# One phase instead of two for the two passes of an attention layer over a graph, with part of the second pass's gathers issued while the first drains

## The chip, the cores and the metric
The kernel runs on one core of a Trainium2 chip. The metric is device time in microseconds of one execution; lower is better. TensorE (PE) does matrix products and transposes, VectorE (DVE) elementwise work, scans and indices, ScalarE (ACT) activations, GpSimd (POOL) issues the indirect DMAs (gathers and scatters by a list of row numbers), SyncE (SP) issues the plain ones.

## The reference
Four graph layers over 50000 nodes and 25000 edges, each followed by a residual and a layer norm. The change touches the third, layer 2, an attention layer in which every edge counts in both directions and every node has a loop to itself:

```python
src = jnp.concatenate([s0, d0, loop])
dst = jnp.concatenate([d0, s0, loop])
proj = (x @ W).reshape(num_nodes, HEADS, OUT_DIM)
scores = leaky_relu(einsum('ehd,hd->eh', proj[src], attn_src) + einsum('ehd,hd->eh', proj[dst], attn_dst), 0.2)
exp = jnp.exp(scores - segment_max(scores, dst)[dst])
attn = exp / segment_sum(exp, dst)[dst]
out = segment_sum(proj[src] * attn[..., None], dst)
...
x = _layernorm(x + elu(out + bias))
```

## The kernel before
The program is a row of phases: isolated nodes, a sort of the edges, layers 0 and 1, layer 2 by destination (`l2d`), layer 2 by source (`l2s`), layer 3. A phase allocates its own buffers and semaphores and ends with `end_phase`: barrier of all engines, clearing of the semaphores, barrier. Each engine has its own straight list of instructions within a phase and waits for others by semaphores alone.

Layer 2 needs every node's sum over edges that arrive (sorted by destination) and over edges that leave (sorted by source). The first pass walks the edges by destination and leaves partial results in a table `big` (50000 rows of 528 floats); the second walks them by source, takes a node's partial result up from `big`, finishes it and writes it back. A pass has n = 49 chunks of CH = 512 edges, each in TPC = 4 parts of 128. Buffers have RING = 8 slots.

For a chunk, SP loads the edge records (`Slots.load`, three DMAs). VectorE makes row numbers of them (`Slots.index`, which ends by raising `ready`). GpSimd gathers the row of each edge's far node from `row` (`other`, four indirect DMAs) and that of its own node (`own`, four more; in the first pass from `row`, in the second from `big`). TensorE, ScalarE and VectorE make scores and run segmented scans (`drop`, `den`, `num`, each carried from chunk to chunk); VectorE and ScalarE finish a node's row in the slot of `own`, and GpSimd scatters it to `big` (four indirect DMAs).

`run_chunks(eng, n, ring, lags, body)` writes this out for each engine: in step i the body gets chunk i - lag for each lag, the first 16 steps and the last six written out, those between as a loop of eight steps a turn, four turns. VectorE has in step i the index of chunk i (IDX, lag 0), scores of i - 2 (SC), scans of i - 3 (SEG), rows of i - 4 (ROW) and the norm of i - 5 (FIN). GpSimd has the gathers of chunk i and the scatter of chunk i - 5. So the last five steps of a pass (49 to 53) have scatters and no gathers, and its first five gathers and no scatters. Within a step VectorE has `L1964` (top, waits for TensorE's rows), `L1970` (scores, waits for the gathers), the scans (`L1148`), then the index (`L1104` to `L1117`), then `y` (`L2034`), on which TensorE waits for the next step.

Of the kernel before, what the change touches and what calls it, by code (L numbers as in the profile page):

```python
# [5 lines left out]
I32 = mybir.dt.int32  # L6
# [80 lines left out]
def hold(eng, w):  # L87


    eng.sem_inc(w["held"], 1)  # L90
# [963 lines left out]
class Slots:  # L1054
# [5 lines left out]
    def __init__(self, P, nc, g, w, table, width, n, backwards):  # L1060
        self.nc, self.g, self.w, self.table, self.width, self.n, self.back = nc, g, w, table, width, n, backwards
        R = self.RING
        self.rec = P.sb("rec", [128, R, TPC, width], I32)
        self.near = P.sb("near", [128, R, 2, TPC], I32)
        self.same = P.sb("same", [128, R, 2, TPC], BF16)

        self.inner = P.sb("inner", [128, R, TPC])
        self.row = P.sb("row", [128, R, TPC])
        self.to = P.sb("to", [128, R, TPC], I32)
        self.of = P.sb("of", [128, R, 2, TPC], I32)  # L1070
        self.landed = P.sems("rec_landed", R)
        self.ready = P.sem("idx_ready")
# [665 lines left out]
def build_layer2(nc, g, w, T, A, by_src):  # L1738

    n = g.ED // CH  # L1740

    width = BIG - BIG_P if by_src else BIG
    at_p = width - (BIG - BIG_P)
    at_x, at_d = at_p + D, at_p + 2 * D
    own_table = T.big.rearrange("n (k c) -> (n k) c", k=2) if by_src else T.row2
    into = T.big.rearrange("n (k c) -> (n k) c", k=2) if by_src else T.big
    halves = T.row2.rearrange("n (k c) -> (n k) c", k=2)
    HALF = ROW2 // 2
    IDX, SC, SEG, ROW, FIN = 0, 2, 3, 4, 5
    with ExitStack() as ctx:  # L1750
        P = Phase(nc, ctx, "l2s" if by_src else "l2d")
        S = Slots(P, nc, g, w, T.rec_s if by_src else T.rec_d[:, 0:2], 2, n, False)
        R = S.RING
        other = P.sb("other", [128, R, TPC, HALF])
        own = P.sb("own", [128, R, TPC, width])
        landing = own[:, :, :, :] if by_src else own[:, :, :, BIG - ROW2:BIG]
# [28 lines left out]
        pe_ = {k: P.sem("pe_" + k) for k in ("step", "value", "rows")}  # L1785
        ac_ = {k: P.sem("ac_" + k) for k in ("spread", "exp", "share", "elu", "rstd", "out", "log")}
        ve_ = {k: P.sem("ve_" + k) for k in ("score", "drop", "num", "top", "z", "y", "stats", "shift")}
        gathered, scattered = P.sems("gathered", R), P.sems("scattered", R)
        with nc.Block() as block:
            @block.sync  # L1790
            def _(sp):
                def step(cs):
                    c = cs[0]
                    start = S.start(sp, c)
                    if c.slot_used():
                        sp.wait_ge(scattered[c.slot], c.landed(64, 1))
                    hold(sp, w)
                    S.load(sp, c, start)
                run_chunks(sp, n, R, [IDX], step)

            @block.gpsimd
            def _(pool):
# [4 lines left out]
                if not by_src:  # L1807
                    nc.gpsimd.memset(own[:, :, :, D:BIG - ROW2], 0.0)
# [13 lines left out]
                bound2 = pool.to_reg(2 * g.N - 1)  # L1822
                bound = bound2 if by_src else pool.to_reg(g.N - 1)

                def step(cs):
                    c = cs[0]
                    if c is not None:
                        pool.wait_ge(S.ready, c.count())
                        hold(pool, w)
                        S.gather(pool, c, 0, other, halves, bound2, gathered)  # L1830
                        S.gather(pool, c, 1, landing, own_table, bound, gathered)
                    c = cs[1]
                    if c is not None:
                        pool.wait_ge(ac_["out"], c.count())
                        hold(pool, w)
                        S.scatter(pool, c, own, into, bound, scattered)
                run_chunks(pool, n, R, [IDX, FIN], step)
                for s in range(R):
                    pool.wait_ge(scattered[s], 64 * turns(n, s, R))

            @block.tensor
            def _(pe):
                mm = nc.tensor.matmul
                pe.wait_ge(made, 1)

                def step(cs):
                    sc, row = cs
                    if row is not None:
                        k = row.slot % 2
                        pe.wait_ge(ve_["num"], row.count())  # L1850

                        if row.has(1):
                            pe.wait_ge(ve_["y"], row.count(1))
                        for t in range(TPC):
                            ts = slice(t * TILE, (t + 1) * TILE)
                            mm(over_rows[:, t, :], over[:, k, ts], pick[:, :], start=True, stop=True)  # L1856
                            mm(den_rows[:, t, :], den[:, k, ts], pick[:, :], start=True, stop=True)
                            last = nc.tensor.transpose(ps_num[:, ts], num[:, k, ts], w["ident"][:, :])
                        last.then_inc(pe_["rows"], 1)
                    if sc is not None:  # L1860
                        k = sc.slot % 2
                        pe.wait_ge(gathered[sc.slot], sc.landed(128))

                        if sc.has(2):
                            pe.wait_ge(ve_["num"], sc.count(2))
                        for t in range(TPC):
                            last = nc.tensor.transpose(ps_value[k][:, t * TILE:(t + 1) * TILE], other[:, sc.slot, t, ROW2_P:ROW2_X],
                                                       w["ident"][:, :])
                        last.then_inc(pe_["value"], 1)
                        pe.wait_ge(ac_["spread"], sc.count())  # L1870

                        if sc.has(2):
                            pe.wait_ge(ve_["drop"], sc.count(2))
                        for t in range(TPC):
                            ts = slice(t * TILE, (t + 1) * TILE)
                            mm(ps_step[k][:, ts], spread_score[:, k, t, :], differ[:, :], start=True, stop=False)
                            if t > 0 or sc.has(1):
                                before = spread_score[:, k, t - 1, :] if t > 0 else spread_score[:, 1 - k, TPC - 1, :]
                                mm(ps_step[k][:, t * TILE:t * TILE + 1], before, carried[:, :], start=False, stop=False)
                            last = mm(ps_step[k][:, ts], S.same[:, sc.slot, 1, t:t + 1].to_broadcast([128, 128]),  # L1880
                                      w["identb"][:, :], start=False, stop=True)
                        last.then_inc(pe_["step"], 1)
                run_chunks(pe, n, R, [SC, ROW], step)

            @block.scalar
            def _(act):
# [3 lines left out]
                def step(cs):  # L1890
                    sc, seg, row, fin = cs
                    if row is not None:
                        act.wait_ge(ve_["top"], row.count())
                        ac(share[:, :, :, :], share[:, :, :, :], ACT.Exp).then_inc(ac_["share"], 1)
                    if sc is not None:
                        act.wait_ge(ve_["score"], sc.count())

                        if sc.has(2):
                            act.wait_ge(pe_["step"], sc.count(1))
                        ac(spread_score[:, sc.slot % 2].rearrange("p t (h d) -> p t h d", h=4),  # L1900
                           score[:, sc.slot % 4].unsqueeze(3).to_broadcast([128, TPC, 4, 32]), ACT.Copy)\
                            .then_inc(ac_["spread"], 1)
                    if seg is not None:
                        k = seg.slot % 2
                        act.wait_ge(ve_["drop"], seg.count())

                        if seg.has(2):
                            act.wait_ge(pe_["rows"], seg.count(2))
                        ac(under[:, :], drop[:, k, :], ACT.Relu, scale=-1.0)
                        ac(over[:, k, :], drop[:, k, :], ACT.Relu)  # L1910
                        act.drain()

                        if seg.has(1):
                            act.wait_ge(ve_["num"], seg.count(1))
                        ac(ps_keep[:, :], under[:, :], ACT.Exp, scale=-1.0)
                        ac(fresh_w[:, :], over[:, k, :], ACT.Exp, scale=-1.0).then_inc(ac_["exp"], 1)
# [551 lines left out]
```

## Time and profile before
| | |
|---|---|
| median of 3 runs | 5343.49 us (5322.61, 5343.49, 5350.77) |
| profiled execution, its own time | 5333.0 us |
| its span, first to last instruction | 5331.3 us |
| busy share: PE, DVE, ACT, POOL | 70%, 69%, 52%, 65% |
| mean granted TensorE clock | 0.752 |
| layer 2, first pass | 2838.0 to 3650.6 us |
| layer 2, second pass | 3662.7 to 4467.8 us |
| layer 3 | 4479.6 to the end |

Times in rows are microseconds from the span's start; "mean ns" are nanoseconds. An idle time in brackets is that of the engine just before the instruction, with what ended it; "issue" means that it waited for nothing that the profile shows. Matmul ends and spans on POOL are modelled and rough; a POOL row of an indirect DMA is the time in which GpSimd issues it, not that of the transfer.

### The profile page before, as it was taken

The page shows a single profiled execution, that of the slowest core. Times are in us where ns is not written, and L with a number is a line of the kernel's source. Part 1 is how long each engine was busy: PE and PEld are TensorE (multiplying, and loading weights), DVE is VectorE, ACT ScalarE, POOL GpSimd, SP SyncE. Part 2 cuts the span into 40 slices and gives each one's busy share as a digit, 9 for nine tenths or more (in the row PEclk, how much of TensorE's full clock was granted, in tenths as well). Part 3 has the DMA queues.
Part 4 walks back from the last instruction along what each step waited for, and adds up shares of the span by engine and source line. Part 5 has one row for each costly group of instructions (what it writes and reads, how often), then busy time and mean ns, then how long its engine had stood idle before and what let it go on. Part 6 is the DMA issues. An engine that isn't in the chain of part 4 may idle for free. (4 is left out here: it accounts for less than half of the span.)

```text
span 5331.3 us, 76348 instructions
## 1 busy us (share of the span) xinstructions
PE 3745.1 (70%) x15842; PEld 2520.4 (47%) x15842; DVE 3700.4 (69%) x13360; ACT 2759.5 (52%) x7455; POOL 3463.3 (65%) x3400
## 2 busy tenths in 40 slices
PE   2999877777769989577884555553555554888886
PEld 2777513444424434255663555553555553444443
DVE  3988797666658888555553777774777774777776
ACT  2999704666646667455552333332444443555554
POOL 3655273666646666477776777775777775677775
PEclk9999889999978899777765555555555555888888
DMA  5999881333368888433332444332333332222221
GB/s 82 348 343 342 284 205 51 89 85 91 82 180 227 218 224 221 114 81 93 91 80 64 111 106 109 105 106 71 81 80 81 80 81 48 46 51 49 50 49 34
DMA packets 1091492, 657.14 MB, mean 123 GB/s; under 512 B 561356, under 2 KB 966628, under 8 KB 1091225
## 3 DMA queue, kind: packets, MB, share of 16 engines
q1 hardware_dynamic: 884032, 361.07, 27.3%
q0 software_dynamic: 131712, 265.79, 17.3%
q10 hardware_dynamic: 75501, 27.80, 2.3%
q14 instruction: 192, 1.57, 0.1%
q8 instruction: 55, 0.90, 0.1%
HBM read 297.61 MB, written 385.47 MB: 128 GB/s over the span
## 5 line engine op out<-in xcount | busy, mean ns | idle before, releaser
L907 PE MATMUL sort_look<-sort_running,sort_oh_row 128*128 128x391 f32 x784 | 386.9, 578 | 4.6 <-ACT sort_junk_a L949 1.8
L1132 POOL DMA_INDIRECT l_xd<-y,l_of x196 | 241.5, 1232 | 216.0 <-DVEq L1118 171.2
L542 POOL DMA_INDIRECT iso_xs<-x,w_ends x196 | 198.7, 1014 | 245.5 <-issue 130.2
L864 POOL DMA_INDIRECT rec_d<-sort_out_d,sort_at x196 | 206.6, 1054 | 217.0 <-DVEq L1049 171.1
L939 ACT ACTIVATE sort_running<-sort_run 128x391 f32<-128x391 f32 x390 | 172.4, 494 | 229.1 <-PE sort_run L898 228.3
L1856 PE MATMUL l2s_ps_cols<-l2s_pick,l2s_over 128*128 128x4 f32 x392 | 90.4, 301 | 278.2 <-DVE l2s_y L2039 275.9
L1856 PE MATMUL l2d_ps_cols<-l2d_pick,l2d_over 128*128 128x4 f32 x392 | 90.4, 301 | 273.2 <-DVE l2d_y L2039 271.0
L980 DVE TENSOR_SCALAR sort_oh_quot<-sort_iota_q,sort_quot 128x391 bf16<-128x391 f16 x784 | 273.4, 349 | 0.0
L1138 POOL DMA_INDIRECT x<-l_out,l_to x196 | 211.8, 1081 | 88.6 <-issue 57.9
L1138 POOL DMA_INDIRECT row<-l_out,l_to x196 | 214.5, 1094 | 80.4 <-issue 54.5
L1132 POOL DMA_INDIRECT l_xs<-big,l_of x196 | 198.3, 1012 | 105.1 <-issue 55.5
L1132 POOL DMA_INDIRECT l_xs<-x,l_of x196 | 206.1, 1051 | 89.9 <-issue 58.3
L907 PEld LDWEIGHTS sort_look<-sort_running,sort_oh_row 128*128 128x128 f32 x784 | 217.4, 321 | 89.5 <-issue 79.3
L1138 POOL DMA_INDIRECT big<-l2d_own,l2d_to x196 | 198.3, 1012 | 82.4 <-issue 56.7
L1138 POOL DMA_INDIRECT big<-l_out,l_to x196 | 195.0, 995 | 85.8 <-issue 57.6
L1138 POOL DMA_INDIRECT big<-l2s_own,l2s_to x196 | 195.1, 995 | 84.3 <-issue 58.5
L1544 ACT ACTIVATE l_out<-l_y,l_shift,l_rstd 128x128 f32<-128x128 f32 x588 | 240.9, 481 | 15.7 <-DVE l_shift L1537 14.7
L1856 PEld LDWEIGHTS l2s_ps_cols<-l2s_pick,l2s_over 128*128 128x128 f32 x392 | 110.3, 342 | 286.1 <-issue 259.6
L1132 POOL DMA_INDIRECT l2d_other<-row,l2d_of x196 | 198.1, 1011 | 73.0 <-issue 58.0
L1132 POOL DMA_INDIRECT l2s_other<-row,l2s_of x196 | 198.0, 1010 | 70.3 <-issue 58.9
L1856 PEld LDWEIGHTS l2d_ps_cols<-l2d_pick,l2d_over 128*128 128x128 f32 x392 | 110.3, 342 | 281.2 <-issue 256.1
L864 POOL DMA_INDIRECT rec_s<-sort_out_d,sort_at x196 | 199.0, 1015 | 65.5 <-issue 65.2
(473 smaller groups left out, 14137.0 us busy)
## 6 DMA issues: line engine op xcount, KB each, us to landing
big<-iso_row SPq DMA_DIRECT2D x98, 528.0 KB
big<-l_f_y SPq DMA_DIRECT2D x96, 528.0 KB
l_f_row<-big SPq DMA_DIRECT2D x48, 1024.0 KB
row<-iso_row SPq DMA_DIRECT2D x98, 272.0 KB, 8.3
row<-sort_blank ACTq DMA_DIRECT2D x24, 1088.0 KB
iso_x_in<-x SPq DMA_DIRECT2D x98, 256.0 KB
x<-iso_x SPq DMA_DIRECT2D x98, 256.0 KB
y<-iso_y SPq DMA_DIRECT2D x98, 256.0 KB
```

The lines of the kernel that those rows point to most:

```text
L542: pool.indirect_dma_start(xs[:, s, t, :], None, T.x, bass.IndirectOffsetOnAxis(ap=T.ends[:, 1, e * TPC + t:e * TPC + t + 1], axis=0), boun ...
L864: pool.indirect_dma_start(table, bass.IndirectOffsetOnAxis(ap=at[:, c.slot, i, t:t + 1], axis=0), out_d[:, c.slot, t, lo:hi], None, bounds ...
L907: mm(here[k], oh_row[:, gr.slot, k, t:GE:GT], running[:, c.slot % 2, k, :], start=True, stop=False)
L939: last = ac(running[:, (c.slot + 1) % 2, k, :], ps_run[k][:, 0:NQ], ACT.Copy)
L980: last = v.tensor_scalar(oh_quot[:, s, k, :], iota_q[0:LE, :], cols(quot[:, k, :], c), None, ALU.is_equal)
L1132: pool.indirect_dma_start(out[:, c.slot, t, :], None, table, bass.IndirectOffsetOnAxis(ap=self.of[:, c.slot, which, t:t + 1], axis=0), bou ...
L1138: pool.indirect_dma_start(table, bass.IndirectOffsetOnAxis(ap=self.to[:, c.slot, t:t + 1], axis=0), rows[:, c.slot, t, :], None, bounds_ch ...
L1544: last = nc.scalar.activation(out[:, t, :], y[:, t, :], ACT.Identity, bias=shift[:, t:t + 1], scale=rstd[:, t:t + 1])
L1856: mm(over_rows[:, t, :], over[:, k, ts], pick[:, :], start=True, stop=True)
```

## The change
Both passes stand in one phase. A class `Pass` holds what each has of its own (records, indices, `other`, semaphores; tiles `l_d_...` and `l_s_...`), while `own` and all work tiles are shared (`l_own`, ...). Each engine has the first pass's list and behind it the second's, with no barrier between. In the first pass's last five steps VectorE also makes the indices of the second pass's chunks 0 to 4, and GpSimd gathers their far rows behind each scatter. Then GpSimd waits until all scatters of the first pass have landed, and gathers the own rows of chunks 0 to 4 from `big`. From there the second pass goes on as before. `own` is 528 columns wide in both passes, and its columns from D to BIG_P are cleared once at the start.

```diff
+class Pass:
+    def __init__(self, P, nc, g, w, T, n, own, by_src):
+        tag = "s_" if by_src else "d_"
+        halves = T.big.rearrange("n (k c) -> (n k) c", k=2)
+        self.by_src = by_src
+        self.S = Slots(P, nc, g, w, T.rec_s if by_src else T.rec_d[:, 0:2], 2, n, False, tag)
+        R = self.S.RING
+        self.own_table, self.into = (halves, halves) if by_src else (T.row2, T.big)
+        self.landing = own[:, :, :, BIG_P:BIG] if by_src else own[:, :, :, BIG - ROW2:BIG]
+        self.rows = own[:, :, :, 0:BIG_P] if by_src else own[:, :, :, :]
+        self.other = P.sb(tag + "other", [128, R, TPC, ROW2 // 2])
...
+        def ahead(fin):
+            i = fin.i - (n - FIN)
+            return Chunk(i, i, 0, R)
+
+        def fetched_ahead(c):
+            return isinstance(c.i, int) and c.i < FIN
...
             @block.sync
...
+                load(to_dst)
+                load(to_src)
...
             @block.gpsimd
...
-                if not by_src:
-                    nc.gpsimd.memset(own[:, :, :, D:BIG - ROW2], 0.0)
+                nc.gpsimd.memset(own[:, :, :, D:BIG_P], 0.0)
...
+                def step(cs):
+                    c, fin = cs
                     if c is not None:
-                        pool.wait_ge(S.ready, c.count())
-                        hold(pool, w)
-                        S.gather(pool, c, 0, other, halves, bound2, gathered)
-                        S.gather(pool, c, 1, landing, own_table, bound, gathered)
-                    c = cs[1]
-                    if c is not None:
-                        pool.wait_ge(ac_["out"], c.count())
-                        hold(pool, w)
-                        S.scatter(pool, c, own, into, bound, scattered)
+                        fetch_other(to_dst, c)
+                        fetch_own(to_dst, c, bound)
+                    if fin is not None:
+                        leave(to_dst, fin, bound)
+                        if c is None:
+                            fetch_other(to_src, ahead(fin))
+                run_chunks(pool, n, R, [IDX, FIN], step)
+
+                for s in range(R):
+                    pool.wait_ge(to_dst.scattered[s], 64 * turns(n, s, R))
+                for i in range(FIN):
+                    fetch_own(to_src, Chunk(i, i, 0, R), bound2)
+
+                def step(cs):
+                    c, fin = cs
+                    if c is not None and not fetched_ahead(c):
+                        fetch_other(to_src, c)
+                        fetch_own(to_src, c, bound2)
+                    if fin is not None:
+                        leave(to_src, fin, bound2)
                 run_chunks(pool, n, R, [IDX, FIN], step)
...
             @block.vector
...
-                    if idx is not None:
-                        S.index(dve, idx, other_scale=2, own_scale=2 if by_src else 1, own_plus=by_src, to_scale=2 if by_src else 1)
+                        if idx is not None and not (by_src and fetched_ahead(idx)):
+                            index(L, idx)
+                        if idx is None and fin is not None and not by_src:
+                            index(to_src, ahead(fin))
...
+                passing(to_dst)
+                passing(to_src)
```

What GpSimd has from the last gathers of the first pass on, before (`l2d` and `l2s` are the two phases; `x24` are the scatters of chunks 43 to 48):

```order
L1132 DMA l2d_other<-row,l2d_of 128x136 x4
L1132 DMA l2d_own<-row,l2d_of 128x272 x4
L1138 DMA big<-l2d_own,l2d_to 50000x528 x24
L1789 UNCONDITIONAL_BRANCH
L117 ISA
L1801 UNCONDITIONAL_BRANCH
L1803 MEMSET l2s_zeros 128x512
```

And in the change, from the first scatters without gathers of their own pass on, to the first scatter of the second pass:

```order
L1138 DMA big<-l_own,l_d_to 50000x528 x8
L1132 DMA l_s_other<-row,l_s_of 128x136 x4
L1138 DMA big<-l_own,l_d_to 50000x528 x4
...
L1132 DMA l_s_other<-row,l_s_of 128x136 x4
L1132 DMA l_own<-big,l_s_of 128x264 x20
L1132 DMA l_s_other<-row,l_s_of 128x136 x4
L1132 DMA l_own<-big,l_s_of 128x264 x4
L1138 DMA big<-l_own,l_s_to 100000x264 x4
```

Five sets of far gathers have moved ahead, each behind a set of scatters; the five sets of own gathers stand in one run of 20.

On VectorE, the first pass's step 49 (the first without an index of its own) between the last scan and the statistics, before:

```order
L1148 SCALAR_TENSOR_TENSOR l2d_num<-l2d_ps_keep,l2d_num,l2d_weighted 128x512
L2034 SCALAR_TENSOR_TENSOR l2d_y<-l2d_own 128x512
L2037 SCALAR_TENSOR_TENSOR l2d_joint<-l2d_own 128x16
L2039 SCALAR_TENSOR_TENSOR l2d_y<-l2d_ps_num,l2d_y 128x512
L2041 SCALAR_TENSOR_TENSOR l2d_joint<-l2d_top,l2d_joint 128x16
```

and in the change, the end of the index and what follows it there:

```order
L1115 TENSOR_SCALAR l_s_same<-l_s_same 128x4
L1117 SCALAR_TENSOR_TENSOR l_s_to<-l_s_inner,l_s_row 128x4
L2097 SCALAR_TENSOR_TENSOR l_y<-l_own 128x512
L2100 SCALAR_TENSOR_TENSOR l_joint<-l_own 128x16
L2102 SCALAR_TENSOR_TENSOR l_y<-l_ps_num,l_y 128x512
```

An index (eight small operations) stands ahead of `y` in each of these steps, and is gone from the second pass's first five. VectorE has 3923 rows before and 3921 in the change.

## Rows read from the trace of the kernel before

**Rows 1.** Busy time by window, layer 2: first pass, second pass (steady stretches).

```profile
core 0: us, PE busy (x) PEld busy (x) DVE busy (x) ACT busy (x) POOL busy (x), PEclk, DMA share, GB/s
2916.00:3587.00 671.00, 371.05 (x1852) 347.32 (x1852) 496.91 (x1696) 246.12 (x593) 512.28 (x509) 0.50 0.40 108
3738.00:4402.00 664.00, 371.04 (x1853) 347.28 (x1852) 487.39 (x1652) 315.67 (x765) 509.01 (x508) 0.50 0.33 80
```

**Rows 2.** VectorE's waits, first pass, 2916 to 3587: in total, times, longest.

```profile
DVE l2d_top L1964 <- PE l2d_ps_num L1858: 115.3, 42, 3.4
...
DVE l2d_share L1966 <- issue: 6.4, 4, 2.0
```

**Rows 3.** Gathers of far rows by tile: ns min/median/max, first and last start.

```profile
L1132 POOL DMA_INDIRECT l2d_other<-row,l2d_of x196: 992/999/1054, 2845.3 to 3590.8; - x196
...
L1132 POOL DMA_INDIRECT l2s_other<-row,l2s_of x196: 992/999/1065, 3667.6 to 4406.1; - x196
```

**Rows 4.** Timeline of GpSimd, 3600 to 3760: start, duration, instruction, idle before.

```profile
3602.53 0.98 POOL L1138 DMA_INDIRECT big<-l2d_own,l2d_to  x1 [0.30 <-issue]
...
3613.05 0.98 POOL L1138 DMA_INDIRECT big<-l2d_own,l2d_to  x1 [5.69 <-ACT l2d_own L1920]
...
3627.05 0.98 POOL L1138 DMA_INDIRECT big<-l2d_own,l2d_to  x1 [9.17 <-ACT l2d_own L1920]
...
3637.72 0.98 POOL L1138 DMA_INDIRECT big<-l2d_own,l2d_to  x1 [5.83 <-ACT l2d_own L1920]
...
3645.76 0.98 POOL L1138 DMA_INDIRECT big<-l2d_own,l2d_to  x1 [3.19 <-ACT l2d_own L1920]
...
3662.68 0.52 POOL L1803 MEMSET l2s_zeros<- 128x512 f32 x1 [12.07 <-POOLq L118]
...
3667.63 1.05 POOL L1132 DMA_INDIRECT l2s_other<-row,l2s_of  x1 [2.75 <-DVEq L1118]
...
3672.90 0.99 POOL L1132 DMA_INDIRECT l2s_own<-big,l2s_of  x1 [0.30 <-issue]
...
3676.82 1.00 POOL L1132 DMA_INDIRECT l2s_own<-big,l2s_of  x1 [0.30 <-issue]
...
3727.84 0.99 POOL L1132 DMA_INDIRECT l2s_other<-row,l2s_of  x1 [5.41 <-DVEq L1118]
...
3738.25 1.02 POOL L1138 DMA_INDIRECT big<-l2s_own,l2s_to  x1 [0.30 <-issue]
...
3743.45 1.04 POOL L1132 DMA_INDIRECT l2s_other<-row,l2s_of  x1 [0.30 <-issue]
...
3753.93 1.02 POOL L1138 DMA_INDIRECT big<-l2s_own,l2s_to  x1 [0.30 <-issue]
```

**Rows 5.** Timeline of VectorE, 3598 to 3718.

```profile
3598.59 1.28 DVE L1148 TENSOR_TENSOR_SCAN l2d_num<-l2d_ps_keep,l2d_num,l2d_weighted 128x512 f32<-128x512 f32 x1
3599.96 0.73 DVE L2034 SCALAR_TENSOR_TENSOR l2d_y<-l2d_own 128x512 f32<-128x512 f32 x1
...
3679.68 0.18 DVE L1970 TENSOR_TENSOR l2s_raw<-l2s_other,l2s_own 128x16 f32<-128x16 f32 x1 [11.40 <-DMA l2s_own<-big,l2s_of]
...
3690.13 0.18 DVE L1970 TENSOR_TENSOR l2s_raw<-l2s_other,l2s_own 128x16 f32<-128x16 f32 x1 [8.34 <-DMA l2s_own<-big,l2s_of]
...
3701.88 0.17 DVE L1964 TENSOR_TENSOR l2s_top<-l2s_ps_cols,l2s_score 128x16 f32<-128x16 f32 x1 [3.52 <-PE l2s_ps_num L1858]
...
3709.46 1.28 DVE L1148 TENSOR_TENSOR_SCAN l2s_num<-l2s_ps_keep,l2s_num,l2s_weighted 128x512 f32<-128x512 f32 x1
...
3711.64 0.69 DVE L2034 SCALAR_TENSOR_TENSOR l2s_y<-l2s_ps_z,l2s_own 128x512 f32<-128x512 f32 x1 [0.17 <-issue]
...
3717.46 0.17 DVE L1964 TENSOR_TENSOR l2s_top<-l2s_ps_cols,l2s_score 128x16 f32<-128x16 f32 x1 [2.95 <-PE l2s_ps_num L1858]
```

**Rows 6.** Busy time by window, layer 3: the steady 700 us, and one stretch of it.

```profile
4550.00:5250.00 700.00, 590.52 (x2439) 321.94 (x2437) 529.49 (x1780) 393.54 (x825) 513.15 (x512) 0.89 0.25 49
...
4750.00:4850.00 100.00, 83.54 (x336) 45.76 (x334) 73.01 (x246) 54.17 (x114) 75.30 (x76) 0.85 0.25 51
```

**Rows 7.** Timeline of GpSimd at the start of layer 2.

```profile
2838.63 3.51 POOL L1808 MEMSET l2d_own<- 128x4096 f32 x1
```

More of the change, by code:

```diff
@@ L1735, in build_layer1, with build_layer2 @@
         end_phase(nc, P)
-def build_layer2(nc, g, w, T, A, by_src):
-    n = g.ED // CH
[L1742 to L1748, printed above, removed]
+class Pass:
[9 more added lines that the diff above has]
+        self.other = P.sb(tag + "other", [128, R, TPC, ROW2 // 2])
+        self.pe_ = {k: P.sem(tag + "pe_" + k) for k in ("step", "value", "rows")}
+        self.ac_ = {k: P.sem(tag + "ac_" + k) for k in ("spread", "exp", "share", "elu", "rstd", "out", "log")}
+        self.ve_ = {k: P.sem(tag + "ve_" + k) for k in ("score", "drop", "num", "top", "z", "y", "stats", "shift")}
+        self.gathered, self.scattered = P.sems(tag + "gathered", R), P.sems(tag + "scattered", R)
+def build_layer2(nc, g, w, T, A):
+    n = g.ED // CH
+    at_p, at_x, at_d = BIG_P, BIG_P + D, BIG_P + 2 * D
+    table = T.row2.rearrange("n (k c) -> (n k) c", k=2)
     IDX, SC, SEG, ROW, FIN = 0, 2, 3, 4, 5
     with ExitStack() as ctx:
[L1751 to L1756, printed above, removed]
+        P = Phase(nc, ctx, "l2")
+        R = Slots.RING
+        own = P.sb("own", [128, R, TPC, BIG])
+        to_dst, to_src = (Pass(P, nc, g, w, T, n, own, by_src) for by_src in (False, True))
         raw = P.sb("raw", [128, TPC, 8])
@@ L1784, in build_layer2 @@
         made = P.sem("made")
[L1785 to L1788, printed above, removed]
+        def ahead(fin):
[3 more added lines that the diff above has]
+            return isinstance(c.i, int) and c.i < FIN
         with nc.Block() as block:
@@ L1791, in _, with load @@
             def _(sp):
[L1792 to L1799, printed above, removed]
+                def load(L):
+                    S = L.S
+                    def step(cs):
+                        c = cs[0]
+                        start = S.start(sp, c)
+                        if c.slot_used():
+                            sp.wait_ge(L.scattered[c.slot], c.landed(64, 1))
+                        hold(sp, w)
+                        S.load(sp, c, start)
+                    run_chunks(sp, n, R, [IDX], step)
+                load(to_dst)
+                load(to_src)
             @block.gpsimd
@@ L1844, in _ @@
                 pe.wait_ge(made, 1)
[L1846 to L1882, printed above, removed]
@@ L1948, in _ @@
+                passing(to_dst)
+                passing(to_src)
             @block.vector
```

360 lines of the change are left out of this document (206 added, 154 removed).

## The prediction, made before the changed kernel had run
> **What bounds the kernel now.** I start with the busy time by window inside layer 2. In the steady stretch of either pass GpSimd is the busiest engine, VectorE is close behind (497 and 487 us), TensorE is about half busy at a granted clock of 0.50 throughout [rows 1]. A busy share does not say who leads, so I go to GpSimd's timeline. In the second pass one round of 12 indirect DMAs (four scatters, four gathers of far rows, four of own rows) runs from 3738.25 to 3753.93, 15.68 us, with only 0.30 us between two of them: nothing is waited for [rows 4]. GpSimd's list of DMAs is the pace there. VectorE comes next: a chunk takes it 15.5 us (3701.88 to 3717.46 is 15.58) [rows 5]. In the first pass VectorE also stands still at L1966 four times, 6.4 us in all, with no engine that it waits for [rows 2]. Its price shows in the gathers of far rows: 49 chunks take from 2845.3 to 3590.8, 745.5 us, in the first pass and from 3667.6 to 4406.1, 738.5 us, in the second [rows 3]. The first pass is 7.0 us longer.
>
> The change leaves the rounds alone, so what matters is the seam. The reader should see three stretches in the GpSimd rows. First the drain: the scatters of chunks 44 to 48 start at 3602.53, 3613.05, 3627.05, 3637.72 and 3645.76, and in four of the five cases GpSimd had waited 3 to 9 us for ScalarE's rows. Then 12.07 us of nothing (last transfer landing, barrier, clearing, barrier). Then the filling: far rows of chunk 0 from 3667.63, its own rows from 3672.90, and the first scatter of the second pass only at 3738.25 [rows 4]. VectorE's rows show the filling from the other side: it can start chunk 0 at 3679.68, when the own rows have landed, and chunk 1 at 3690.13, again waiting for them [rows 5].
>
> **The drain, with fetches in it.** Each of five drain steps gets four more gathers on GpSimd, behind the step's scatter, and one more index calculation on VectorE. A set of four gathers takes 5.25 us (3667.63 to 3672.90; 5.22 once it is running), four scatters 5.2 us (3738.25 to 3743.45) [rows 4]. The index costs VectorE the difference between a step with it and one without: from the start of the `num` scan to the `y` operation 3709.46 to 3711.64 is 2.18 us with, 3598.59 to 3599.96 is 1.37 us without, so 0.8 us [rows 5]. It lies between `num` and `y`, and TensorE waits for `y`, so it is on the drain's chain; each step is late by 0.8 us more than the one before. GpSimd then goes:
> scatter 44 from 3602.5, far rows 0 until 3612.9; scatter 45 from 3613.9 (3613.05 + 0.8), far rows 1 until 3624.2; scatter 46 from 3628.7, far rows 2 until 3639.0; scatter 47 from 3640.2, far rows 3 until 3650.5; scatter 48 could start at 3645.8 + 3.2 = 3649.0 but GpSimd is free only at 3650.5, so until 3655.7; far rows 4 until 3660.9.
> Most of the 26 us of gathers lies in the old waits; what it costs is 5 us on the last scatter, and far rows 4, 5.2 us, behind it. The eight record loads on SP's queue go out early and wait for nobody.
>
> **The seam.** The barrier, the clearing and GpSimd's setup between the passes go; in their place stands a wait for all scatters. Behind that wait are the own rows of chunks 0 to 4, and all compute engines wait for those. How long the last scatter takes to land is not in a row. From below it is nothing beyond its issue; from above it is the whole 12.07 us of the old gap [rows 4]. The nearest row is a gather: its last part starts at 3676.82 and VectorE goes on at 3679.68, 2.86 us later [rows 4, 5]. Since 5.2 us of far rows 4 lie in front of the wait, I take nothing; if it took the whole gap, the own rows would start at 3655.4 + 12.1 = 3667.4 and be 6.5 us later.
> So own rows of chunk 0 start at 3660.9 instead of 3672.90: **12.0 us** earlier.
>
> **The filling.** Before, chunk 1's rows came 10.45 us after chunk 0's (3679.68 to 3690.13 [rows 5]), since far and own rows alternated. Now only own rows are left, 5.2 us a chunk: another **5.2 us**. Chunk 0 starts at about 3667.7 and chunk 1 at 3672.9. From there VectorE's own chain leads: 11.75 us to the next step (3701.88) and 15.58 to the one after (3717.46) [rows 5]; own rows of chunks 2 and 3 land at about 3678 and 3683 and so are there in time (3684.7, 3699.4). The index of chunk 4 no longer stands in a step: **0.8 us**. That of chunk 3 gives nothing, because VectorE waited 3.52 us for TensorE right behind it. GpSimd waits for the index of chunk 5, as before (5.41 us at 3727.84 [rows 4]), and this wait ends 18.0 us earlier. Behind it GpSimd has the list it had: two sets of gathers, then the first scatter, at 3720.2 instead of 3738.25. The ratio of GpSimd's 15.68 to VectorE's 15.5 is unchanged, so the rest of the pass, its drain and layer 3 just move.
>
> Against it stands the larger clearing of the shared buffer once at the start, 4352 instead of 4096 columns: 3.51 us x 256/4096 = 0.2 us [rows 7].
> **Sum:** 12.0 + 5.2 + 0.8 - 0.2 = 17.8 us saved.
>
> The profiled execution took 5333.0 us (span 5331.3), so 5315 by its own time. The median of the runs shown is 5343.5, 10.5 higher, within their spread of 28 us; from it the sum gives 5325.7. I forecast the middle, **5320 us**. A measurement of this kernel tells about 0.5%, 27 us, from no change; the saving is two thirds of that.
>
> **Code placement.** VectorE's stall at L1966 comes once in about eight chunks, which is once a turn of the loop, only in the first pass's loop [rows 2]; its price is the 7.0 us of [rows 3]. What moves is small: in the order of VectorE's instructions the first loop stands where it did and the second two rows earlier (the index rows that the drain gains are those that the filling loses, and two branches are gone). I take the stalls as they are, and keep both ends: 7.0 us gained if the first pass loses them, 7.0 us lost if the second pass gets them.
> The Trainium skill, "Runtime: NRT & Kernel Launch", section "Instruction fetch mechanics", says that a taken branch whose target is not in the small window already fetched makes the engine wait for a fetch. By that rule any loop as long as these should stall at each turn, in both passes, and the change would keep both as they are; this trace agrees in the first pass (6.4 us at four places) and not in the second. By the rule alone the sum stays at 17.8; by the rule applied to a second loop that had been lucky it would be 10.8.
>
> **Rivals.**
> 1. *The second pass's loop gets the stalls.* For it: the same code shape has them in the first pass [rows 2]; against it: two rows of shift. Time 5320 + 7 = 5327.
> 2. *The first pass's loop loses them.* The same evidence, other sign: 5320 - 7 = 5313.
> 3. *The seam gives less.* The landing of the last scatter, or a slower chain of five index calculations, takes up to 6.5 us, or chunk 1 waits for the compute chain rather than its rows and the 5.2 us are not had: 5325 to 5327.
> 4. *It ends slower.* The place is layer 3, by TensorE's clock. Layer 3 is TensorE's (590 of 700 us busy) at a mean granted clock of 0.89, and a stretch at 0.85 has 336 matmuls in 100 us, where the mean is 2439/7 = 348: the work goes with the clock [rows 6]. The clock comes up from 0.50 after layer 2 [rows 1]; when and how far it rises could depend on what ran before. Layer 3 is about 850 us: a mean clock lower by 2.1% (0.87) eats the 18 us, one lower by 5.3% (0.84) makes the kernel slower by over 0.5%, and 0.80 throughout would give about 5320 + 96 = 5416. Against it: layer 2 ends in the same way, with the same pace, the same idle TensorE behind it and the same gap. The same in reverse, 0.94, gives 5275.
> 5. *The change does nothing*, since the waits merely move: it would need VectorE's chain to start where it does now, at 3690. The rows speak against it, as it waits for own rows both times [rows 5]. 5338.
>
> **How the numbers follow.** Forecast as summed 0.63; rival 1 0.10; rival 2 0.07; rival 3 0.10; rival 4 0.03 and its reverse 0.03; rival 5 0.04. The range reaches from the lowest run less the largest mechanical gain (5322.6 - 24.8 = 5298) to the highest run less the smallest (5350.8 - 17.8 + 6.5 + 7.0 = 5346), which takes in all but rival 4. Since the saving itself stands at 18 us and medians of three move by about 10, a fifth of the forecast's share falls beyond 27 us: 0.13, with half of rival 2 and the reverse of 4 about 0.20. Slower by over 0.5% is rival 4 alone and a little spread, 0.04. The rest, 0.76, is within 0.5%.
>
> **What would show it.** In the changed kernel's trace: far rows of the second pass on GpSimd between the last scatters; the last scatter 5 us later against the far rows' start, 20 own gathers in one run right behind it with no gap; VectorE's chunk 0 about 12 us and chunk 1 about 17 us earlier; GpSimd's wait for the index of chunk 5 still there, longer (about 22 us), and the first scatter of the second pass 18 us earlier; then rounds of 15.68 us. I am wrong if a gap of several us stands ahead of the own gathers, if the rounds grow, if stalls stand in the second loop, or if layer 3 has another clock.

## The result, and the profile after

| | before | changed |
|---|---|---|
| median of all runs | 5332.7 us (22 runs, 5321.2 to 5350.8) | 5322.0 us (22 runs, 5296.9 to 5334.7) |
| ratio to before, 95% interval | | 0.9979 (0.9970 to 0.9988) |
| span of the profiled execution | 5331.3 us | 5322.5 us |
| layer 2 in it, memset of `own` to last scatter | 1628.2 us | 1611.9 us |
| layer 3 in it, the rest up to its last row | 851.6 us | 855.7 us |

The kernel is faster by 11 us (6 to 16 by the interval). Two later sets of runs of the same changed kernel gave 5309.3 us (0.9961, 0.9947 to 0.9974, 9 runs) and 5315.2 us (0.9964, 0.9950 to 0.9977, 5 runs), by the ratio 21 and 19 us. Such sets of whole runs can't be compared to a few us, since a run's time goes with the TensorE clock that it was granted: in 22 runs of the kernel before, the correlation of time and mean granted clock is -0.77, some 26 us for 0.01. The changed kernel's runs had 0.7514 on average in the first set and 0.7539 in the second, which by that slope is some 6 of the 13 us between the two medians. Inside layer 2 the traces are far steadier than whole runs: in the nine traces of this study, whose kernels share all code ahead of layer 2, its memset starts anywhere from 2829.6 to 2847.3, and layer 3, whose code nobody touched, took 843 to 857 us; its shortest (843.2) had a mean granted clock of 0.87, its two longest (855.7 and 857.3) 0.85. So from here on times inside layer 2 are counted from that memset, 2838.63 before ([rows 7]) and 2841.75 in the changed kernel; an instruction that stands 3.1 us later than before has not moved.

The steady stretches of the changed kernel, as in [rows 1] (columns: window and length, then busy us and count of each engine, TensorE's granted clock, DMA share, GB/s):

```profile
core 0: us, PE busy (x) PEld busy (x) DVE busy (x) ACT busy (x) POOL busy (x), PEclk, DMA share, GB/s
2920.00:3590.00 670.00, 370.38 (x1848) 346.81 (x1848) 495.15 (x1693) 245.46 (x591) 511.86 (x508) 0.50 0.40 108
3724.00:4388.00 664.00, 370.60 (x1850) 346.85 (x1850) 488.70 (x1651) 315.30 (x764) 508.73 (x508) 0.50 0.32 80
```

Hardly anything in them has changed. The tiles of gathered and scattered rows (ns min/median/max, first and last start), against [rows 3]:

```profile
L1132 POOL DMA_INDIRECT l_d_other<-row,l_d_of x196: 992/999/1054, 2848.7 to 3594.2; - x196
L1132 POOL DMA_INDIRECT l_s_other<-row,l_s_of x196: 991/1000/1060, 3611.2 to 4392.6; - x196
L1138 POOL DMA_INDIRECT big<-l_own,l_s_to x196: 978/987/1025, 3723.8 to 4453.7; - x196
```

The first pass's far gathers take 745.5 us, as before. The second pass's begin 17.0 us behind the last of the first pass (76.8 before), but end only 16.7 us earlier, counted from the memset (1567.5 before, 1550.8 now). The seam on GpSimd, against [rows 4]:

```profile
3606.00 0.98 POOL L1138 DMA_INDIRECT big<-l_own,l_d_to  x1 [0.30 <-issue]
3611.15 1.05 POOL L1132 DMA_INDIRECT l_s_other<-row,l_s_of  x1 [0.31 <-issue]
...
3617.34 1.02 POOL L1138 DMA_INDIRECT big<-l_own,l_d_to  x1 [1.23 <-ACT l_own L1972]
...
3632.24 1.02 POOL L1138 DMA_INDIRECT big<-l_own,l_d_to  x1 [4.28 <-ACT l_own L1972]
...
3643.82 1.02 POOL L1138 DMA_INDIRECT big<-l_own,l_d_to  x1 [0.95 <-ACT l_own L1972]
...
3654.29 1.02 POOL L1138 DMA_INDIRECT big<-l_own,l_d_to  x1 [0.30 <-issue]
...
3659.49 1.04 POOL L1132 DMA_INDIRECT l_s_other<-row,l_s_of  x1 [0.31 <-issue]
...
3664.75 1.00 POOL L1132 DMA_INDIRECT l_own<-big,l_s_of  x1 [0.30 <-issue]
...
3713.40 0.99 POOL L1132 DMA_INDIRECT l_s_other<-row,l_s_of  x1 [22.90 <-DVEq L1118]
...
3723.79 1.02 POOL L1138 DMA_INDIRECT big<-l_own,l_s_to  x1 [0.30 <-issue]
...
3729.00 1.05 POOL L1132 DMA_INDIRECT l_s_other<-row,l_s_of  x1 [0.30 <-issue]
...
3739.48 1.02 POOL L1138 DMA_INDIRECT big<-l_own,l_s_to  x1 [0.30 <-issue]
```

The reader is to see that far rows lie in the old waits of the drain, that no gap stands between the last far row and the first own row (3664.75), and that the one long idle time left, 22.90 us, is a wait for VectorE's index of chunk 5. VectorE in the same place, against [rows 5]:

```profile
3671.56 0.18 DVE L2031 TENSOR_TENSOR l_raw<-l_s_other,l_own 128x16 f32<-128x16 f32 x1 [20.58 <-DMA l_own<-big,l_s_of]
3676.79 0.18 DVE L2031 TENSOR_TENSOR l_raw<-l_s_other,l_own 128x16 f32<-128x16 f32 x1 [4.45 <-DMA l_own<-big,l_s_of]
3688.53 0.17 DVE L2025 TENSOR_TENSOR l_top<-l_ps_cols,l_score 128x16 f32<-128x16 f32 x1 [4.30 <-PE l_ps_num L1905]
```

Chunk 0's rows land 11.2 us earlier (3679.68 - 3671.56 + 3.1), chunk 1's 16.5 us. At the first scatter of the second pass 17.6 us are saved, at the last far gather 16.7, at the end of layer 2 16.3. The profiled span fell by 8.8 us only, since layer 2 began 3.1 us later and layer 3 was 4.1 us longer.

### The profile page after: what moved, and what is told of

The parts are those of the page before. It is cut to its first block and busy times, and to the rows that moved or that the text cites. A ratio compares the mean times of both kernels' runs of the same rounds, so it can differ in the third digit from the quotient of the medians.

```text
span 5322.5 us, 76294 instructions
## 1 busy us (share of the span) xinstructions
PE 3754.3 (71%) x15842; PEld 2521.9 (47%) x15842; DVE 3701.7 (70%) x13360; ACT 2760.3 (52%) x7454; POOL 3467.3 (65%) x3391
## 5 line engine op out<-in xcount | busy, mean ns | idle before, releaser
L1903 PE MATMUL l_ps_cols<-l_pick,l_over 128*128 128x4 f32 x784 | 180.7, 301 | 551.9 <-DVE l_y L2102 547.5
L1903 PEld LDWEIGHTS l_ps_cols<-l_pick,l_over 128*128 128x128 f32 x784 | 220.5, 341 | 567.9 <-issue 517.1
L1923 PE MATMUL l_ps_step<-l_differ,l_spread_score 128*128 128x128 f32 x784 | 295.7, 481 | 123.1 <-ACT l_spread_score L1952 123.1
L1923 PEld LDWEIGHTS l_ps_step<-l_differ,l_spread_score 128*128 128x128 f32 x784 | 197.1, 312 | 162.5 <-ACT l_spread_score L1952 162.3
L1132 POOL DMA_INDIRECT l_s_other<-row,l_s_of x196 | 198.3, 1012 | 83.0 <-issue 59.8
L1138 POOL DMA_INDIRECT big<-l_own,l_s_to x196 | 195.2, 996 | 84.7 <-issue 58.5
L142 ACT ACTIVATE l_rstd<-l_mv,w_eps 128x4 f32<-128x4 f32 x196 | 58.3, 297 | 365.3 <-DVE l_mv L136 343.5
L1132 POOL DMA_INDIRECT l_d_other<-row,l_d_of x196 | 198.0, 1010 | 72.6 <-issue 58.0
```

The source lines that it names most:

```text
L142: nc.scalar.activation(rstd, mv, ACT.Ln, bias=eps[:, 0:1])
L1132: pool.indirect_dma_start(out[:, c.slot, t, :], None, table, bass.IndirectOffsetOnAxis(ap=self.of[:, c.slot, which, t:t + 1], axis=0), bou ...
L1138: pool.indirect_dma_start(table, bass.IndirectOffsetOnAxis(ap=self.to[:, c.slot, t:t + 1], axis=0), rows[:, c.slot, t, :], None, bounds_ch ...
```

## The experiments

Layer 2 of every kernel cut into six stretches, in us: from the memset to the first scatter, to the first pass's last scatter, to the second pass's first own gather (seam), to its first scatter (filling), to its last gather of far rows, and to its last scatter (drain). The last column is their sum, but for rounding:

| kernel | start | pass 1 | seam | filling | pass 2 | drain | layer 2 |
|---|---|---|---|---|---|---|---|
| before | 77.2 | 733.8 | 23.3 | 65.3 | 667.9 | 60.7 | 1628.2 |
| changed | 77.4 | 739.1 | 6.5 | 59.0 | 668.8 | 61.1 | 1611.9 |
| far rows behind the wait | 77.5 | 737.0 | 8.9 | 64.3 | 668.2 | 61.1 | 1617.0 |
| index at the step's end | 79.9 | 731.1 | 6.6 | 62.3 | 668.2 | 52.8 | 1600.9 |
| indices 5 to 7 early | 77.4 | 739.5 | 6.6 | 47.5 | 677.3 | 60.7 | 1608.9 |
| padded loops | 79.7 | 735.0 | 6.6 | 59.1 | 675.1 | 61.1 | 1616.6 |
| indices early and late | 69.5 | 739.0 | 6.6 | 47.5 | 680.0 | 53.2 | 1595.7 |

**The changed kernel again, twice.** No edit. The first was to tell whether layer 3's 4.1 us belong to the change.

> The changed kernel once more, with another profile. Theory A (the seam saves what the first trace shows, 16.5 us in layer 2, and the rest of the program is the same): layer 2 from its first gather to its last scatter takes 1605 us again, against 1621.5 before; layer 3 takes 851 to 856 us as either profile had it, without a system. Theory B (layer 3 pays a part back, because its code stands elsewhere): layer 3 again 856 us, 4 us more than before, and the medians 11 us apart rather than 16.

Layer 2 was 1612.0 us again and layer 3 850.5 us. The second repeat, run beside the last two experiments:

> The changed kernel once more, beside the other two on one chip. If the seam's 16.3 us of layer 2 are all there is: layer 2 takes 1612.0 us from its first memset to its last scatter for the third time, layer 3 lies in 843 to 856 us like that of all kernels so far, and the ratio lies between the 0.9979 and the 0.9961 of the two comparisons made, near 0.997.

Layer 2 1612.2 us, layer 3 846.8 us. Three traces of one kernel give layer 3 846.8 to 855.7 us, with before's 851.6 in the middle: layer 3's extra in the profiled pair is scatter, not an effect of the change. Its mean granted clock was 0.85 in the trace with 855.7 us and 0.86 in the other two.

**Far rows behind the wait.** One phase and one wait, but nothing of the second pass fetched during the drain; its indices 0 to 4 are still made there.

```diff
-                        if c is None:
-                            fetch_other(to_src, ahead(fin))
...
                 for i in range(FIN):
+                    fetch_other(to_src, Chunk(i, i, 0, R))
                     fetch_own(to_src, Chunk(i, i, 0, R), bound2)
```

> One part of the change undone: one phase and the indices made in the drain, but far rows of chunks 0 to 4 gathered only behind the wait for all scatters, in turn with their own rows. If landing takes about 3 us (the nearest row, 2.86): last scatter about 3.3 us earlier than in the changed kernel (no far gathers in the drain), a gap of about 2 us ahead of the first far gather, chunk 0 about 3 us earlier or later than 3665 on the old scale against 3668 with the far rows ahead, chunk 1 10.4 us behind chunk 0, so 2 to 3 us more in all than the changed kernel: the barrier is then worth most of the gain and the fetch ahead little. If landing took the larger part of the old 12 us gap: a gap of 8 us or more, and 8 to 10 us more than the changed kernel.

5320.2 us, 0.9976 (0.9964 to 0.9987, 12 runs). GpSimd at the seam:

```profile
3652.54 0.98 POOL L1138 DMA_INDIRECT big<-l_own,l_d_to  x1 [0.30 <-issue]
3656.14 1.05 POOL L1132 DMA_INDIRECT l_s_other<-row,l_s_of  x1 [2.61 <-DMA big<-l_own,l_d_to]
```

The last scatter lands 2.61 us behind its issue; of the old 12.07 us the other 9.5 were the boundary of two phases. The 4.95 us from the memset to the first far gather (3662.68 to 3667.63 in [rows 4]), setup and a wait for the first index, have gone with it. VectorE then gets its chunks 10.45 us apart, as before the change:

```profile
3668.14 0.17 DVE L2030 TENSOR_TENSOR l_raw<-l_s_other,l_own 128x16 f32<-128x16 f32 x1 [20.73 <-DMA l_own<-big,l_s_of]
3678.59 0.17 DVE L2030 TENSOR_TENSOR l_raw<-l_s_other,l_own 128x16 f32<-128x16 f32 x1 [9.67 <-DMA l_own<-big,l_s_of]
```

By layer 2, one phase with one wait is worth 11.3 us (1628.2 to 1617.0), the fetches in the drain 5.0 us more. The seam alone is 14.4 us shorter; 3.2 us of that go back in the first pass (733.8 to 737.0), nearly all in its drain, whose steps carry the indices.

**Index at the step's end.** Takes the index off the way from `num` to `y`, in the whole of both passes.

```diff
-                        if idx is not None and not (by_src and fetched_ahead(idx)):
-                            index(L, idx)
-                        if idx is None and fin is not None and not by_src:
-                            index(to_src, ahead(fin))
                         dve.drain()
                         if row is not None:
...
                             ln_aggregate(nc, stats, mv, TPC).then_inc(ve_["stats"], 1)
+                        if idx is not None and not (by_src and fetched_ahead(idx)):
+                            index(L, idx)
+                        if idx is None and fin is not None and not by_src:
+                            index(to_src, ahead(fin))
```

> The changed kernel with the index moved in every step of VectorE from between num and y to the step's end, where it waits 2.9 us for TensorE anyway. Theory A (GpSimd's list of 12 DMAs is the pace, VectorE's stalls at the first loop reach it only because VectorE has no slack): rounds stay at 15.68 us in the second pass, the first pass loses its 7 us over the second, in all 5 to 9 us faster than the changed kernel, and the drain's steps are no longer later by 0.8 us each. Theory B (the index is not on VectorE's chain): nothing changes, the two passes stay 7 us apart.

5296.6 us, 0.9936 (0.9922 to 0.9950, 5 runs). As long as VectorE waits for no gathers, its step is now 14.7 us (15.58 in [rows 5]):

```profile
3743.39 0.17 DVE L2025 TENSOR_TENSOR l_top<-l_ps_cols,l_score 128x16 f32<-128x16 f32 x1 [2.23 <-PE l_ps_num L1905]
...
3758.10 0.17 DVE L2025 TENSOR_TENSOR l_top<-l_ps_cols,l_score 128x16 f32<-128x16 f32 x1 [2.23 <-PE l_ps_num L1905]
```

and in the second pass, 3730 to 4390 (total us, times, longest), it comes to wait for gathers, which it never does there in the changed kernel:

```profile
DVE l_top L2025 <- PE l_ps_num L1905: 84.6, 39, 2.2
DVE l_raw L2031 <- DMA l_own<-big,l_s_of: 27.4, 31, 1.0
```

Yet the far gathers of both passes run out in the same time (746.3 us against 745.5 in the first, 668.2 against 668.8 from the first scatter in the second): in the steady stretches GpSimd goes from DMA to DMA with 0.30 us between, so its list alone is the pace. The expectation had the first pass lose its 7 us over the second; it did not. GpSimd's waits for VectorE's index in its loop (three in the changed kernel, 3.4 us beyond the usual 0.30 each) are gone, but 2.6 us came back in the filling, where the indices come later, and 1.5 us in DMAs that take longer to issue (last section). The gain is in the two drains. From last far gather to last scatter it is 57.7 us instead of 64.0 in the first pass and 52.8 instead of 61.1 in the second. VectorE is at the heels of the gathers when they run out: it takes up the last chunk's scores 1.9 us behind the end of the issue of its last own gather, and 10.1 us behind it in the changed kernel. The second filling gives 3.3 us back (59.0 to 62.3), as the index of chunk 5 comes later. The edit moves code as well, and both of VectorE's loops have a stall at their top now (first and second loop, below); with VectorE ahead of GpSimd it costs the passes nothing that can be seen.

```profile
DVE l_top L2025 <- issue: 11.8, 3, 4.1
DVE l_top L2025 <- issue: 10.0, 3, 3.4
```

What follows: in the steady part a faster VectorE buys nothing; at a drain it does, since only VectorE's arrears are left there.

**Indices 5 to 7 early.** VectorE computes them before it enters the second pass's loop, so GpSimd doesn't wait for them in the filling (`indexed_ahead(c)` is true of chunks 0 to 7).

```diff
-                        if idx is not None and not (by_src and fetched_ahead(idx)):
+                        if idx is not None and not (by_src and indexed_ahead(idx)):
                             index(L, idx)
...
                 passing(to_dst)
+                for i in range(FIN, R):
+                    dve.drain()
+                    index(to_src, Chunk(i, i, 0, R))
                 passing(to_src)
```

> The changed kernel with the indices of chunks 5 to 7 of the second pass made while VectorE waits for chunk 0's own rows. GpSimd's wait of 22.9 us for chunk 5's index goes; it then waits for ScalarE's first result and sends the first scatter about 12 us earlier. Theory A (GpSimd's list sets the pass): the pass ends 8 to 10 us earlier. Theory C (VectorE's own chain of steps sets it, GpSimd is held by the index of each step): GpSimd's head start is lost in waits for indices within a few rounds, and the pass ends only 2 to 3 us earlier, for the three indices that left the chain.

5312.0 us, 0.9964 (0.9948 to 0.9979, 8 runs), no faster than the changed kernel's repeats. GpSimd:

```profile
3708.49 1.02 POOL L1138 DMA_INDIRECT big<-l_own,l_s_to  x1 [11.37 <-ACT l_own L1991]
...
3754.25 1.04 POOL L1132 DMA_INDIRECT l_s_other<-row,l_s_of  x1 [9.49 <-DVEq L1118]
```

The first scatter comes 11 us earlier, and three rounds on GpSimd stands 9.49 us for chunk 8's index. The filling gains 11.5 us and the pass gives 8.5 back; layer 2 keeps 3.0, near the three indices (3 x 0.8 = 2.4) that VectorE no longer computes inside its steps. If GpSimd's list were the pace alone, the head start would have stayed. The index of chunk 8 is made in VectorE's step 8, so GpSimd can't get ahead of VectorE's chain of steps by more than the indices made early.

**Padded loops.** 64 instructions that do nothing stand on VectorE ahead of the first loop, so that both loops lie elsewhere.

```diff
+                for _ in range(64):
+                    dve.drain()
                 passing(to_dst)
```

> The changed kernel with 64 drains put on VectorE ahead of the first pass, which do nothing but move both of its loops by 64 instructions. Theory (the 2 us stall at each turn of the first loop depends on where the loop's code stands): the stall of 7.0 us in four turns changes by several us, or the second loop's 1.8 us grows. Rival (it depends on the length of the loop's body only, 40 small operations more in the first pass): 7.0 and 1.8 us as before, and layer 2 longer only by the drains themselves, under 1 us.

5330.7 us, 0.9999 (0.9986 to 1.0013, 10 runs): no gain is left in the program's time. VectorE's stalls (waits for no engine: total, times, longest). In the changed kernel, first loop and second:

```profile
DVE l_share L2027 <- issue: 7.0, 4, 2.3
...
DVE l_share L2027 <- issue: 1.8, 4, 0.5
```

In the padded one, first loop and second:

```profile
DVE l_share L2028 <- issue: 0.9, 4, 0.2
...
DVE l_top L2025 <- issue: 15.9, 3, 5.3
```

The second loop has a long step once a turn (here 4134.82 - 4116.94 = 17.88 us):

```profile
4116.94 0.17 DVE L2025 TENSOR_TENSOR l_top<-l_ps_cols,l_score 128x16 f32<-128x16 f32 x1 [2.94 <-PE l_ps_num L1905]
...
4134.82 0.18 DVE L2025 TENSOR_TENSOR l_top<-l_ps_cols,l_score 128x16 f32<-128x16 f32 x1 [5.29 <-issue]
```

The stall at the turn moved from the first loop into the second. The first pass became 4.1 us shorter (739.1 to 735.0), the second 6.3 longer, and the start 2.3 longer: layer 2 is 4.6 us longer in all. Layer 3, too, has a longer stall a turn there (first row) than the unpadded kernel beside it (second):

```profile
DVE l_shift L1537 <- issue: 16.1, 3, 5.4
```

```profile
DVE l_shift L1537 <- issue: 10.2, 6, 3.5
```

Layer 3 is 10.5 us longer in the padded trace (857.3 against 846.8), with 5.9 us of it in that stall, and its granted clock was lower as well (0.85 against 0.86, the column ahead of the last two; padded first):

```profile
4477.00:5334.00 857.00, 673.15 (x2744) 369.90 (x2744) 598.85 (x2008) 445.63 (x932) 590.43 (x593) 0.85 0.23 46
```

```profile
4467.00:5313.00 846.00, 669.33 (x2744) 368.18 (x2744) 598.78 (x2008) 445.25 (x932) 588.98 (x592) 0.86 0.24 47
```

Layer 2's 4.6 us are shown to come from the padding. Of the rest of the 15.5 us between the two medians (5315.2 and 5330.7), how much is placement and how much the clock is not separated, and only one amount of padding was run.

**Indices early and late.** The index at the step's end, and those of chunks 0 to 7 of each pass ahead of its loop (`index_ahead(dve, index, to_dst, 0)` before `passing(to_dst)`, `index_ahead(dve, index, to_src, FIN)` before `passing(to_src)`).

> The changed kernel with the index at the end of VectorE's step (as in the second experiment) and with the indices of all chunks 0 to 7 of each pass made ahead of chunk 0 (for the first pass while VectorE waits for the first gathers, for the second behind its drain). If GpSimd's list is the pace once VectorE has slack, its waits of 5.8 and 4.9 us in the first filling and of 26.1 us in the second go, and return in part as a wait for the index of chunk 8: layer 2 another 5 to 9 us shorter than the 1600.9 us of the second experiment, the program 30 to 36 us faster than before the change. If the loss is given back as in the third experiment, layer 2 stays at 1599 to 1601 us.

5293.5 us, 0.9923 (0.9909 to 0.9937, 5 runs), the fastest median here, 41 us under the kernel before by the ratio and 37 by the medians of the same set; from the index at the step's end alone (0.9936) the intervals don't part it. Layer 2 is 5.1 us shorter than there, at the lower end of the 5 to 9 expected. GpSimd waits once in each pass for chunk 8's index:

```profile
2951.96 1.04 POOL L1132 DMA_INDIRECT l_d_other<-row,l_d_of  x1 [8.29 <-DVEq L1118]
...
3748.85 1.05 POOL L1132 DMA_INDIRECT l_s_other<-row,l_s_of  x1 [12.11 <-DVEq L1118]
```

so most of both head starts is given back again, although VectorE's step is 14.7 us against GpSimd's 15.7 here. What is left against the changed kernel is the two drains, 57.8 against 64.0 us and 53.2 against 61.1, and 1.7 us of the 7.9 by which the first scatter comes earlier (69.5 against 77.4).

## Why the prediction held, and where a step did not

- **The number.** 5320 us forecast and 5322.0 measured is nearer than the reasoning earned. The middle took the kernel before at about 5338 us, and it came to 5332.7 in 22 runs; the saving of the medians came to 11 us and not 18. The two misses cancel, and that is luck. What can be judged is layer 2, where 16.3 us stand against 17.8.
- **The drain with fetches in it.** Scatters 45 to 48 start at 3617.34, 3632.24, 3643.82, 3654.29; less 3.1 us that is 3614.2, 3629.1, 3640.7, 3651.2 against 3613.9, 3628.7, 3640.2, 3650.5. The cost of an index in a drain step, 0.8 us, and of a set of gathers, 5.2 us, were right to 0.2 us a step.
- **The seam.** Own rows of chunk 0 at 3661.6 by before's clock, predicted 3660.9: 11.3 us saved (forecast 12.0). The landing that I took as nothing was 2.61 us and lay under the 5.2 us of far rows; the far-rows-behind-the-wait kernel shows it bare.
- **The filling.** Chunk 1 follows chunk 0 by 5.23 us instead of 10.45. The wait for chunk 5's index is 22.90 us (about 22), and the first scatter came 17.6 us earlier (18.0). Right; the sum of 17.8 stood at 17.6 there.
- **"The rest of the pass, its drain and layer 3 just move": missed by 1.3 us in layer 2.** 0.9 us of the gain went in the pass and 0.4 in the drain. 0.6 us of the 0.9 are two gathers on GpSimd, 0.61 and 0.62 us behind the DMA ahead of them instead of 0.30, each about ten us behind one of VectorE's 0.4 us stalls at L2027; that the one makes the other is likely and not shown. Yet Rival 1 did not come in the unpadded kernel: the second loop's short waits for nothing changed their place rather than grew. Before, in 3738 to 4402, VectorE had 6.7 us of them besides those at `y`, of which

```profile
DVE l2s_score L1979 <- issue: 2.1, 8, 0.4
DVE l2s_num L1148 <- issue: 1.7, 4, 0.4
DVE l2s_share L2007 <- issue: 1.6, 5, 0.3
```

  and in the change 2.8 us, of which 1.8 at L2027. The prediction took the second loop as free of stalls, having read the four long ones alone. The padded kernel shows the rival in full: layer 2 is then only 11.7 us better than before (4.6 us worse than the changed kernel), and the program's time is no better at all. I had given code placement ends of plus and minus 7 us; the padded kernel's ratio lies 0.0035 from the repeat beside it (0.9964 to 0.9999), about 19 us. My bounds left out that placement acts on layer 3's loop and on the first pass too, and that the clock's scatter lies on top.
- **"VectorE's stall at L1966 ... its price is the 7.0 us": wrong in size.** The 7.0 us between the passes have two parts, and the trace of before already held both. The stalls reach GpSimd as three waits for VectorE's index, 3.8 us beyond the usual 0.30 each:

```profile
POOL l2d_other L1132 <- DVEq L1118: 4.7, 3, 2.0
```

  The other part is on GpSimd's side: seven of the first pass's indirect DMAs took 1.4 us to issue instead of 1.0, 2.9 us in all (eight and 3.4 us in the changed kernel), and none of the second pass's. Taking the stall from the first loop by padding (7.0 to 0.9 us) shortened that pass's far gathers by 3.4 us (745.5 to 742.1), half of the 7.0.
- **"GpSimd's list of DMAs is the pace there": half right.** The early indices show that a head start of GpSimd is lost again, so VectorE's chain sets the time of the first chunks; the index at the step's end shows that a faster VectorE doesn't shorten the pass, so GpSimd's list sets the rest. The two run within 0.2 us a round (15.68 and 15.5). The seam's gain was kept because both engines start earlier by nearly the same amount.
- **Rival 4**, layer 3 at another clock, did not come as an effect of the change: its steady stretch is at 0.88 (0.89 before, [rows 6]), and its length, 846.8 to 855.7 us, holds before's. But the same clock is at work from run to run, with or without the change, as the section on the result shows.

```profile
4537.00:5237.00 700.00, 589.77 (x2427) 323.79 (x2426) 525.12 (x1764) 389.83 (x817) 511.62 (x511) 0.88 0.23 49
```

The saving of the whole program, 11, 21 and 19 us in three sets of runs, lies around layer 2's 16.3. The first and the others differ by more than chance would often give (0.9979 against 0.9961 and 0.9964, intervals that hardly touch). The granted clock of the runs accounts for a part; why it was lower in the first set, and the rest, stay open.

## What to carry to other kernels

Between two phases look at what the last transfer, the barrier, the clearing and the refilling cost one by one, and fetch across the seam whatever does not depend on the phase before; the fetches fit into the waits of the drain. A head start of one engine is lost at the next thing that it needs from the other: what counts is work taken off both, or work that moves out of the chain that is left when the transfers run out. A gain of a third of a percent is of the size of what a loop's place and the granted clock do, so try it with a little padding and judge it by the stretch that it touches.

## What the runs showed of the hardware

- **Code placement** has a price on VectorE of about 2 us a turn or of nearly none, by where the loop lies: the changed kernel's long stalls were 2.1 to 2.3 us in the first loop and at most 0.5 us in the second; with 64 instructions of padding they were at most 0.4 and 5.3 us, and the 5.3 us made the step 2.2 us longer (17.9 against 15.7), because VectorE waits there for TensorE anyway. The Trainium skill, "Runtime: NRT & Kernel Launch", section "Instruction fetch mechanics", says that a taken branch to a target outside the pages already fetched must wait for the fetch. The runs agree in kind, since only placement was changed; that this stall is such a fetch no row here shows.
- **The issue of an indirect DMA is lengthened where it starts under a `y` that reads both inputs from SBUF.** SBUF is the core's working memory, PSUM the one that TensorE writes its results to. GpSimd and, below it, VectorE in the changed kernel's first pass:

```profile
3587.18 0.98 POOL L1138 DMA_INDIRECT big<-l_own,l_d_to  x1 [0.30 <-issue]
3588.46 1.43 POOL L1138 DMA_INDIRECT big<-l_own,l_d_to  x1 [0.30 <-DVEq L1118]
```

```profile
3587.82 0.34 DVE L1115 TENSOR_SCALAR l_d_same<-l_d_same 128x4 bf16<-128x4 bf16 x1 [0.44 <-issue]
3588.34 0.69 DVE L2097 SCALAR_TENSOR_TENSOR l_y<-l_own 128x512 f32<-128x512 f32 x1 [0.19 <-issue]
```

  The small operation ends at 3588.16, with the issue of the DMA before. Then `y` starts, 0.12 us ahead of the next issue, which takes 1.43 us and ends 0.86 us behind `y`. It is so throughout: in the nine traces 87 issues start 0.08 to 0.39 us behind the start of this `y`, and all take 1.21 to 1.49 us and end 0.85 to 0.92 us behind its end; no other issue of the first passes took over 1.15 us, but for two more behind the same `y`. The second pass gives the comparison. Its `y` is as long, but takes one input from `ps_z` in PSUM, and 44 issues that start 0.29 to 0.46 us behind it take 0.98 to 1.03 us, where 21 at the same distance in the first pass take 1.08 to 1.30. One such pair, from the second pass with the index at the step's end:

```profile
3874.41 0.69 DVE L2093 SCALAR_TENSOR_TENSOR l_y<-l_ps_z,l_own 128x512 f32<-128x512 f32 x1
3874.75 1.00 POOL L1132 DMA_INDIRECT l_own<-big,l_s_of  x1 [0.30 <-issue]
```

  The Trainium skill, "SBUF — State Buffer", section "SBUF: two separate sides", says that VectorE and GpSimd share a pair of ports as an exclusive lock, which a VectorE operation takes in a 2-port mode, or with two SBUF inputs against a GpSimd operation that reads SBUF. The longer issues and the short ones of the second pass agree with it; that this lock is the cause is argued, as no run changed where `y` reads from and nothing else.
- **A scatter of 128 rows lands 2.61 us behind the end of its issue**, and the boundary of two phases costs 9.5 us more, by one trace with the boundary and one without.
